# The output part of the last batch in two halves of two token tiles, with new instruction lists for the last batch

**Trace summary.** One profiled execution on the slowest core, in us unless ns is written; L12 is line 12 of the kernel. 1 busy time (PEld: TensorE's weight loads), 2 busy tenths in 40 slices (PEclk: granted clock), 3 DMA queues, 4 the chain that ended last, 5 costly groups with the idle time before them and its releaser, 6 DMA issues.

```text
span 1969.5 us, 41524 instructions
## 1 busy us (share of the span) xinstructions
PE 1841.2 (93%) x12508; PEld 1309.0 (66%) x12508; DVE 1598.7 (81%) x5214; ACT 900.4 (46%) x1816; POOL 1102.8 (56%) x788
## 2 busy tenths in 40 slices
PE   9578899999999999999999999999999999999986
PEld 3134667676776767676776767676676767677765
DVE  6969978888888978888887978888897888888762
ACT  1115454454535454454645554453645444453532
POOL 3424747464655746564665746565664746465471
PEclk9769999999999999999999999999999999999998
DMA  4523223232322323232223323232222322232110
GB/s 138 174 93 89 63 75 117 73 88 69 105 64 82 88 73 106 73 95 73 85 64 99 89 73 106 62 95 83 76 74 73 116 73 88 70 106 67 40 65 22
DMA packets 129154, 165.44 MB, mean 84 GB/s; under 512 B 9821, under 2 KB 90718, under 8 KB 129028
## 3 DMA queue, kind: packets, MB, share of 16 engines
q1 hardware_dynamic: 129034, 164.29, 28.6%
HBM read 127.85 MB, written 36.41 MB: 83 GB/s over the span
## 4 chain that ended last, share of the span: by engine, by line
PE 59%; DVE 20%; issue 14%; ACT 3%; DMA 1%; DVEq 1%; POOL 1%; SPq 1%; ACTq 0%; POOLq 0%
PE ps L738 11%; PE ps L729 11%; PE ps L679 8%; PE ps L696 4%; PE ps L579 4%; PE ps L602 3%; PE ps L636 3%; DVE nmax L994 3%; PE ps L711 3%; PE ps L589 3%; PE ps L652 2%; PE ps L632 2%; DVE ps L994 2%; DVE st L916 2%; DVE slot L1061 1%
## 5 line engine op out<-in xcount | busy, mean ns | idle before, releaser
L1132 POOL TENSOR_TENSOR Pr<-Pr,Tz 128x768 f32<-128x768 f32 (+2 forms) x384 | 477.9, 1273 | 243.7 <-ACT Pr L802 242.7
L994 DVE CUSTOM_DVE_ANT_0 ps<-ps,future 128x512 f32<-128x512 f32 (+3 forms) x1024 | 474.9, 517 | 52.7 <-issue 52.4
L802 ACT ACTIVATE Pr<-ps 128x384 f32<-128x384 f32 x512 | 243.0, 489 | 370.0 <-PE ps L636 367.1
L729 PE MATMUL ps<-catT,w 128*128 128x256 f32 x1024 | 237.3, 380 | 0.7 <-ACT catT L867 0.7
L602 PE MATMUL ps<-KS,QS 108*128 108x512 bf16 (+3 forms) x1024 | 217.2, 303 | 21.0 <-DVE nmax L994 14.7
L738 PE MATMUL ps<-w,gT 128*128 128x256 f32 x1024 | 233.0, 381 | 0.9 <-ACT gT L878 0.9
L791 ACT ACTIVATE ps<-ps 128x512 f32<-128x512 f32 x256 | 150.5, 588 | 132.4 <-PE ps L632 130.2
L1024 DVE SCALAR_TENSOR_TENSOR Pr<-ps,Tz 128x512 f32<-128x512 f32 x256 | 175.0, 684 | 41.3 <-ACT ps L791 37.9
L738 PEld LDWEIGHTS ps<-w,gT 128*128 128x128 f32 x1024 | 190.9, 190 | 25.8 <-ACT gT L878 1.3
L729 PEld LDWEIGHTS ps<-catT,w 128*128 128x128 f32 x1024 | 189.7, 190 | 26.7 <-ACT catT L867 1.0
L696 PE MATMUL ps<-wdT,hqT 128*128 128x256 f32 x768 | 178.2, 381 | 0.7 <-ACT hqT L843 0.7
(11 more groups left out here) (213 smaller groups left out, 3247.9 us busy)
## 6 DMA issues: line engine op xcount, KB each, us to landing
Tz<-kernel_rows SPq DMA_DIRECT2D x128, 512.0 KB, 3.8
KS<-k_parts SPq DMA_DIRECT2D x32, 384.0 KB
QS<-q_parts SPq DMA_DIRECT2D x64, 192.0 KB
hY<-in_x SPq DMA_DIRECT2D x20, 512.0 KB, 4.8
xn<-in_x SPq DMA_DIRECT2D x16, 512.0 KB, 3.6
out<-y SPq DMA_DIRECT2D x16, 512.0 KB, 3.0
q_parts<-q_sp SPq DMA_DIRECT2D x16, 384.0 KB, 3.3
k_parts<-k_sp SPq DMA_DIRECT2D x16, 384.0 KB, 2.4
```

What stands on the lines that cost most here:

```text
L729: ins = mm(dst[:, i * n:(i + 1) * n], w1[:, c, f * P:(f + 1) * P], catT[:, c, hf * n:(hf + 1) * n], start=c == 0, stop=c == KD - 1)
L802: inc(af(Pr[:, p % 4, e, at:at + wd], src[:, 0:wd], ACT.Exp), "a_exp")
L994: ins = v.tensor_tensor_reduce(o, o, future[:, S - n:S], -1.0, 3e38, ALU.add, ALU.min, nmax[:, 2 * pl + e, it:it + 1])
L1132: ins = g.tensor_tensor(a, a, Tz[:, p % 2, :, P * j:P * j + PAST[j]], ALU.mult)
```

**Timings so far.**

| | us |
|---|---|
| median of 3 executions | 1970.54 |
| lowest, highest | 1969.98, 1972.34 |
| the profiled execution, its own time | 1971.34 |
| span of the profiled execution | 1969.5 |

**Reference program.**

```python
x = L0_attn_x                       # (16, 512, 256) float32: B, S, D
xn = layernorm(x)
# attention: 16 heads of 16, causal, with a positional kernel made per batch and head
v = xn @ v_w + v_b
scores = take(causal_kern, doff) + qm + km + MIX * (qc @ kc.T) / sqrt(CR)
ctx = softmax(where(causal, scores, -1e9)) @ v
attn_out = ctx @ out_w + out_b
h = ln(xn + attn_out, ln1_g, ln1_b)
ffn = gelu(h @ ffn_w1 + ffn_b1) @ ffn_w2 + ffn_b2          # 256 -> 1024 -> 256
s = ln(h + ffn, ln2_g, ln2_b)
# gate: FP4-quantised gated network, 256 -> 704 -> 256
g = silu(fp4_linear(silu(fp4_linear(xn, w_gate)) * fp4_linear(xn, w_up), w_down))
out = x + s * g
```

**Modification.** In the tail, layer norm 1, the transposes, their copy to SBUF, the addition of the second bias, layer norm 2, the gate product, the addition of x and the store are each done for two token tiles at a time, half 0 (tiles 0 and 1) and half 1 (tiles 2 and 3). The two copies of the transposed h (one for each 128 features) become one copy for each half. x for the last addition is loaded into xn, not into hY, as soon as xnb has been made from xn. The counts on which the engines wait follow. The feed-forward's matmuls and Gelus are the same, with hT.1 between f1.0.2 and f1.0.3. The lists of the end part are laid out anew on all engines but SP in the "last" section too: on DVE hr.3 moves from behind ctxt.3 to behind muld.7.0 and lnc2 goes ahead of dn.1; on ACT gscopy goes ahead of the tail's f1.0.0; on POOL ln2 goes behind mul.7; on PE, DVE and ACT many of the earlier steps of the last batch change places. The lists of the head and of the middle batches stay.

The lists are cut here to the lines in which the tail stands; all else is whole.

```diff
--- before.py
+++ after.py
@@ -201,56 +201,58 @@
     end=dict(
         sync="""
             last:T.0 last:load.1 last:T.1 last:T.2 last:T.3 last:mio.1 last:T.4 last:T.5 last:T.6 last:T.7 last:fin
-            tail:fin
+            tail:xr tail:fin.0 tail:fin.1
         """,
         gpsimd="""
...
-            last:mul.3 last:hq.2 last:mul.4 last:hr.2 last:mul.5 last:hq.3 last:ln2 last:mul.6 last:mul.7 last:fin
-            last:hr.3 tail:ln1 tail:lnb1 tail:ln2 tail:fin
...
+            last:mul.3 last:hq.2 last:mul.4 last:hr.2 last:mul.5 last:hq.3 last:mul.6 last:mul.7 last:ln2 last:fin
+            last:hr.3 tail:ln1.0 tail:ln1.1 tail:lnb1.0 tail:lnb1.1 tail:ln2.0 tail:fin.0 tail:ln2.1 tail:fin.1
         """,
         vector="""
...
-            last:ln2 last:muld.7.0 last:muld.7.1 last:dn.1 last:dn.2 last:ctxt.1 last:lnc2 last:lnb2 last:ctxt.2
-            last:ctxt.3 last:hr.3 tail:out.0 tail:out.1 tail:ln1 tail:lnc1 tail:lnb1 last:dn.3 tail:f2.0 tail:f2.1
-            tail:f2.2 tail:f2.3 tail:ln2 tail:lnc2 tail:lnb2
...
+            last:ln2 last:muld.7.0 last:hr.3 last:muld.7.1 last:lnc2 last:dn.1 last:dn.2 last:ctxt.1 last:lnb2
+            last:ctxt.2 last:ctxt.3 tail:out.0 tail:ln1.0 tail:out.1 tail:lnc1.0 tail:lnb1.0 tail:ln1.1 tail:lnc1.1
+            last:dn.3 tail:lnb1.1 tail:f2.0 tail:f2.1 tail:ln2.0 tail:lnc2.0 tail:lnb2.0 tail:f2.2 tail:f2.3
+            tail:ln2.1 tail:lnc2.1 tail:lnb2.1
         """,
         tensor="""
...
-            last:sc.7.4 last:sc.7.5 last:dn.2 last:pv.2 last:pv.3 last:ctxt.2 last:ctxt.3 tail:cT tail:out.0
-            tail:out.1 last:tr.3.0 last:tr.3.1 last:dn.3 tail:hT tail:f1.0.0 tail:f1.0.1 tail:f1.0.2 tail:f1.0.3
-            tail:f1.1.0 tail:f2.0 tail:f2.1 tail:f1.1.1 tail:f1.1.2 tail:f1.1.3 tail:f2.2 tail:f2.3
...
+            last:sc.7.3 last:sc.7.4 last:sc.7.5 last:dn.2 last:pv.2 last:pv.3 last:ctxt.2 last:ctxt.3 tail:cT
+            tail:out.0 tail:out.1 last:tr.3.0 last:tr.3.1 last:dn.3 tail:hT.0 tail:f1.0.0 tail:f1.0.1 tail:f1.0.2
+            tail:hT.1 tail:f1.0.3 tail:f1.1.0 tail:f2.0 tail:f2.1 tail:f1.1.1 tail:f1.1.2 tail:f1.1.3 tail:f2.2
+            tail:f2.3
         """,
         scalar="""
...
-            last:tr.2.0 last:tr.2.1 last:sc.7.4 last:sc.7.5 last:dn.1 last:dn.2 last:ctxe.2 last:ctxe.3 tail:cT
-            last:tr.3.0 last:tr.3.1 tail:hT last:dn.3 tail:f1.0.0 tail:f1.0.1 tail:f1.0.2 tail:f1.0.3 tail:f1.1.0
-            tail:f1.1.1 tail:f1.1.2 tail:f1.1.3 tail:gscopy
...
+            last:tr.2.1 last:sc.7.3 last:sc.7.4 last:sc.7.5 last:dn.1 last:dn.2 last:ctxe.2 last:ctxe.3 tail:cT
+            last:tr.3.0 last:tr.3.1 tail:hT.0 last:dn.3 tail:gscopy tail:f1.0.0 tail:f1.0.1 tail:f1.0.2 tail:hT.1
+            tail:f1.0.3 tail:f1.1.0 tail:f1.1.1 tail:f1.1.2 tail:f1.1.3
         """,
     ),
@@ -294,6 +296,8 @@
 
 def c_uses(s):
 
+    if s[0] == "hT" and len(s) == 2:
+        return [s]
     n = {"cT": 2, "xqT": 2, "hT": 2, "gu": 2}.get(s[0], 1 if s[0] in ("pv", "ctxt", "out", "tr", "dn", "f1", "f2") else 0)
     return [s + (i,) for i in range(n)]
 
@@ -542,6 +546,13 @@
                     r = rows_d[b, 2 * p:2 * p + 2, :]
                     src = bass.AP(tensor=r.tensor, offset=r.offset, ap=[[1, P], [ROW, 2], [1, S]])
                     sp.dma_start(Tz[:, p % 2], src).then_inc(d_T[p % 2].sem, 16)
+                elif k == "xr":
+                    E["g_xnb"].wait(sp, b - 1)
+                    sp.dma_start(xn[:], x_b[b - 1]).then_inc(d_xr.sem, 16)
+                elif k == "fin" and which == "tail":
+                    tt = slice(2 * s[1], 2 * s[1] + 2)
+                    E["g_fin"].wait(sp, b - 1, s[1])
+                    sp.dma_start(out_b_[b - 1][:, tt, :], y2[:, tt, :]).then_inc(d_out.sem, 16)
                 elif k == "fin":
                     E["g_hb2"].wait(sp, b - 1)
                     E["pe_hT"].wait(sp, b - 1)
@@ -711,6 +722,15 @@
                             ins = mm(dst[:, i * D:(i + 1) * D], catT[:, c, t * P:(t + 1) * P], ow[:, c, :],
                                      start=c == 0, stop=c == KD - 1)
                     inc(ins, "pe_out")
+                elif k == "hT" and which == "tail":
+                    hf, n = s[1], S // 2
+                    E["v_h"].wait(pe, b - 1, hf)
+                    dst = c_bank(s)
+                    for c in range(KD):
+                        for i in range(2):
+                            ins = nc.tensor.transpose(dst[:, c * n + i * P:c * n + (i + 1) * P],
+                                                      hY[:, 2 * hf + i, c * P:(c + 1) * P], ident[:])
+                    inc(ins, "pe_hT")
                 elif k == "hT":
                     E["v_h"].wait(pe, b - 1, 0)
                     for c in range(KD):
@@ -720,7 +740,7 @@
                         inc(ins, "pe_hT")
                 elif k == "f1":
                     _, hf, u = s
-                    E["a_hT"].wait(pe, b - 1)
+                    E["a_hT"].wait(pe, b - 1, hf if which == "tail" else 1)
                     dst = c_bank(s + (0,))
                     n = S // 2
                     for i in range(2):
@@ -860,6 +880,12 @@
                         if which != "tail":
                             E["pe_xqT"].wait(act, b)
                         inc(af(catT[:, c, :], bank(c_plan, s + (c,)), ACT.Copy), "a_cT")
+                elif k == "hT" and which == "tail":
+                    hf, n = s[1], S // 2
+                    E["pe_hT"].wait(act, b - 1, hf)
+                    E["pe_out"].wait(act, b - 1, hf)
+                    inc(af(catT[:, :, hf * n:(hf + 1) * n], bank(c_plan, s).rearrange("p (c n) -> p c n", c=KD), ACT.Copy),
+                        "a_hT")
                 elif k == "hT":
                     for c in range(KD):
                         E["pe_hT"].wait(act, b - 1, c)
@@ -908,32 +934,40 @@
                     E[name].wait(dve, bb_, k)
                     inc(v.tensor_tensor(z, z, m, ALU.subtract), name)
 
-            def layernorm_statistics(y, i, ready):
-
-                for t in range(T):
+            def tokens_of(i, s):
+
+                if which == "tail":
+                    return 2 * i + s[1], range(2 * s[1], 2 * s[1] + 2)
+                return i, range(T)
+
+            def layernorm_statistics(y, i, s, ready):
+                k, ts = tokens_of(i, s)
+                tt = slice(ts[0], ts[-1] + 1)
+                for t in ts:
                     if t in ready:
                         E[ready[t][0]].wait(dve, b - 1, ready[t][1])
                     ins = v.bn_stats(st[:, t, :], y[:, t, :])
                 inc(ins, "v_bn")
-                E["v_bn"].wait(dve, b - 1, i)
-                v.tensor_copy(ve[:], st[:, :, 0])
-                for t in range(T):
+                E["v_bn"].wait(dve, b - 1, k)
+                v.tensor_copy(ve[:, tt], st[:, tt, 0])
+                for t in ts:
                     ins = v.bn_aggr(mv[:, t, :], st[:, t, :])
                 inc(ins, "v_ag")
-                E["v_ag"].wait(dve, b - 1, i)
-                inc(v.tensor_scalar(ve[:], mv[:, :, 1], EPS, None, ALU.add), "v_ve")
-
-            def layernorm_center(y, g, i):
-
-                E["v_ve"].wait(dve, b - 1, i)
-                for t in range(T):
+                E["v_ag"].wait(dve, b - 1, k)
+                inc(v.tensor_scalar(ve[:, tt], mv[:, tt, 1], EPS, None, ALU.add), "v_ve")
+
+            def layernorm_center(y, g, i, s):
+                k, ts = tokens_of(i, s)
+                E["v_ve"].wait(dve, b - 1, k)
+                for t in ts:
                     ins = v.scalar_tensor_tensor(y[:, t, :], y[:, t, :], mv[:, t, 0:1], g[:], ALU.subtract, ALU.mult)
                 inc(ins, "v_c")
 
-            def layernorm_finish(y, beta, i):
-                E["v_c"].wait(dve, b - 1, i)
-                E["g_rstd"].wait(dve, b - 1, i)
-                for t in range(T):
+            def layernorm_finish(y, beta, i, s):
+                k, ts = tokens_of(i, s)
+                E["v_c"].wait(dve, b - 1, k)
+                E["g_rstd"].wait(dve, b - 1, k)
+                for t in ts:
                     ins = v.scalar_tensor_tensor(y[:, t, :], y[:, t, :], rstd[:, t:t + 1], beta[:], ALU.mult, ALU.add)
                 inc(ins, "v_h")
 
@@ -1092,22 +1126,22 @@
                     inc(v.tensor_tensor(hY[:, tt, :], bank(c_plan, s + (0,)).rearrange("p (t d) -> p t d", t=2),
                                         xnb[:, tt, :], ALU.add), "v_y")
                 elif k == "ln1":
-                    layernorm_statistics(hY, 0, {0: ("v_y", 0), 2: ("v_y", 1)})
+                    layernorm_statistics(hY, 0, s, {0: ("v_y", 0), 2: ("v_y", 1)})
                 elif k == "lnc1":
-                    layernorm_center(hY, row["ln1_g"], 0)
+                    layernorm_center(hY, row["ln1_g"], 0, s)
                 elif k == "lnb1":
-                    layernorm_finish(hY, row["ln1_b"], 0)
+                    layernorm_finish(hY, row["ln1_b"], 0, s)
```

(68 more changed lines are left out.)

18 lines of the change are left out of this document (3 added, 15 removed).

**Outcome.** Change in run time: -0.48%.

| | before | changed |
|---|---|---|
| median, us | 1971.44 (6 executions) | 1962.21 (6 executions) |
| lowest, highest | 1969.98, 1974.41 | 1959.96, 1962.96 |
| the profiled execution, its own time | 1971.34 | 1959.96 |
| its span | 1969.5 | 1958.2 |

The ratio is 0.9952 with a 95% interval of 0.9941 to 0.9963: 9.2 us by the medians.

The account below looks back on a forecast made before the run. The kernel's end was taken as one serial path: about 5 us saved after the feed-forward, 1.7 ahead of it, zero from the new lists; 1970.5 less 6.7 gives 1963.8 us, range 1959.5 to 1967.3.

Parts of the forecast that it names:

- what follows the feed-forward: From the last f2 matmul to the kernel's end, 14.1 us before: halving the work left there saves together about 5 us.
- what leads to it: Layer norm 1 and gate tile before the feed-forward: f1 near 1924.0 instead of 1926.28; 1.7 us stay after added transposes.
- the new order of the last batch's steps: Last batch, PE busy 94.4 of 100 us: new lists put at zero, plus or minus 2.5 us.
- DVE's centring: Layer norm 2 after the last f2 matmul: centring takes 1.70 us for four tiles; two save about 0.8 us.
- GpSimd's two large operations: After the last f2 matmul: the two GpSimd operations of 2.34 us halve, 2.3 us saved.
- The reciprocal root: Layer norm 2 on GpSimd, about 1.0 us: then ends after the centring and keeps 0.2 us of its saving.
- the store's issue to the end: Last stretch of the kernel, 3.4 us: half the bytes may save 0.3 us.
- the statistics: Layer norm 2 after the last f2 matmul: the statistics lose some 0.9 us.
- half 0 of h: Ahead of the feed-forward: ready near 1921 where all of h was ready at 1924.4; the gain not all kept.
- the last gate tile: Ahead of the feed-forward: still binds PE; with hr.3 earlier on DVE it comes about 1.6 us earlier, hT.0 near 1922.7.
- The second group of transposes: Transposes of half 1 between the f1 matmuls: add 0.55 us.

**Why the prediction was right, and which of its terms were off.**

The prediction said that the end of the kernel is a serial path, that the halves take 5.0 us out of what follows the feed-forward and 1.7 us out of what leads to it, and that the new order of the last batch's steps is worth nothing: 6.7 us, 1963.8 us. Measured were 1962.21 against 1971.44 us, 9.2 us, inside the range of 1959.5 to 1967.3. The mechanism was right behind and ahead of the feed-forward; the new order was put at nothing and was worth 1.9 us in its stage, which the 2.5 us allowed for it covered.

**The main cause.** Behind the last f2 matmul nothing overlaps, and there the work for four token tiles became work for two. That stretch took 14.14 to 14.20 us in the four kernels that keep it whole and 8.79 to 8.86 us in the five that have it in halves, whatever their lists: 5.3 us of the 9.4 by which the end of the kernel got shorter. With the halves alone, under the old lists, the kernel ran at 0.9970 of the time before; with the new lists alone at 1.0000; with both at 0.9952. The intervals of the first and the last just overlap (0.9957 to 0.9982 and 0.9941 to 0.9963), so what the lists add to the halves is seen in the profiles and is not certain in the time.

**After the feed-forward: 5.0 predicted, 5.3 measured.** The terms were right in kind. DVE's centring fell from 1.70 to 0.91 us, each of GpSimd's two large operations from 2.34 to 1.26. The terms written down add up to 4.9, and some small ones were off. The reciprocal root, taken as unchanged at 1.02 us, took 0.71 for two columns, and so ended ahead of the centring and kept nothing of the gain. From the store's issue to the end went from 3.4 to 2.6 us where 0.3 less was put down. On the other side the statistics lost 0.78 us and not 0.9, and GpSimd's two operations 2.15 and not 2.3, by the starts of the operations.

**Ahead of the feed-forward: 1.7 predicted, 2.2 measured (2.67 won, 0.44 given back by the second group of transposes).** The prediction said that half 0 of h would be early and that the last gate tile would then bind TensorE. So it was: half 0 was ready 8.23 us behind the context transposes, and the transposes of h, behind the gate tile's down projection in TensorE's list, started at 9.66, as that ended. The term that was too small is how much earlier the gate tile would come: 1.6 us predicted, 1.87 measured (its down projection starts 6.97 us behind the context transposes and not 8.84). The second group of transposes cost 0.44 us where 0.55 was put down.

Both moves are needed for this. Before, this stretch and the feed-forward took 42.70 us together, at clock 1.00. With an early gate tile and layer norm 1 whole they took 42.70 again, once idle time was filled so that the clock stayed at 1.00. With the halves and a late gate tile they took 43.35 us under the old lists and 44.15 with only DVE's part of that tile put back; in both the clock fell in this stretch. Without what that cost (1.1 and 1.7 us by the same steps at clock 1.00) they would be some 42.3 and 42.5, which is an estimate. With both moves they took 40.47. In the measured time the place of that one step of DVE does not show: 1962.35 us with it put back, 1962.21 without.

**The new lists: zero predicted, 1.9 us measured in their own stage.** This is the term that was missed, though the allowance of 2.5 us held it. The reasoning was that TensorE is busy 94.4 of 100 us there, so that no order can gain much. The matmuls and their number are the same, but their busy time fell from 91.17 to 89.56 us, which is 1.6 of the 1.9. In the kernel before, TensorE waited four times within 3.5 us, 2.14 us in all, mostly for banks of scores that ScalarE and VectorE had not yet freed and 0.28 us for layer norm 1 of the batch before. The granted clock then went to 0.50 (1.2 GHz) for some 3 us, and the matmuls behind, which had no slack, ran at half speed. The dip came in all three profiled kernels that have the old order of TensorE's steps there and in none of the six that have another. With only the first score steps put ahead of a group of gate matmuls on TensorE and ScalarE, and two steps of DVE moved, the stage took 95.48 us instead of 97.20; with DVE's two moves alone it took 97.18. The Trainium skill says in "TensorE: Matmul & The Clock Gate", section "Part 1: The HAM clock gate", that the slow clock is the default and that activity lifts it; this trace agrees, with 0.50 behind the stretch of waits and 1.00 again some 3 us later under load.

**What the prediction left out altogether: the clock in the tail.** A gate tile that is early while layer norm 1 is still whole makes TensorE idle for 2 us in one piece, and the feed-forward behind it took 31.85 and 31.51 us instead of 29.08. With 14 extra transposes of the identity matrix in that gap it took 29.08 again, at clock 1.00. This is why the new lists alone were worth nothing, and why taking layer norm 1 whole again cost 5.1 us of the profile and not 2.2: 2.2 by itself, at equal clock, and 2.9 by the clock that was lost. In the changed kernel's profiled execution the clock stayed at 1.00 through the last batch's tail.

**What stays open.** The clock's dips are partly chance: the 16 matmuls of the output projection, behind waits of nearly the same length (0.74 and 0.69 us), took 3.72 us in the kernel before and 6.25 in the one with the halves under the old lists, whose TensorE steps are the same up to there, and the down projection of the gate tile took 2.86 and 4.54 us behind equal waits of 1.67 and 1.66 us. Each kernel has one profile, so how often each dip comes is not known; what ties the dip in the attention stage to TensorE's old order is three profiles that have both and six that have neither. The Trainium skill says in the same section that the same kernel sees a different number of slow matmuls from run to run, there at the kernel's start; no kernel was profiled twice here, and what these profiles show is the like for equal steps late in two kernels. Of the 1.9 us of the lists it was shown that the order of scores and gate matmuls can bring them, not that no other of the many moves would.

**What to carry to other kernels.**

What stands behind the last matmul of a program is paid in full; splitting it so that half is done while TensorE still works saved 5.3 of 14.1 us here, and the halves can be priced from the durations of the whole. When an order of steps is judged, count TensorE's idle time by where it lies as well as by its sum: here a stretch of 2 us of waiting cost another 2.4 to 2.8 us in the feed-forward behind it. Shortening one input of a wait (here the gate tile) without the other (layer norm 1) can make the kernel no faster, by moving idle time into one piece.

**What the runs showed of the hardware that was not expected.**

- TensorE's granted clock went to 0.50 behind 1.97 us without any matmul (the new lists with the tail whole), and behind a stretch of 3.5 us in which TensorE was busy for 1.77 us (by the busy time from 1828.5 to 1832.0 in the kernel before). With 14 transposes of the identity matrix in the like gap of the kernel with only the end halved, 1.69 us of work, it stayed at 1.00.
- Two VectorE operations on SBUF (tensor_scalar on 128 x 704 values) that take 0.53 and 0.52 us elsewhere took 2.55 us in the kernel before and 2.70 us with DVE's part of the last gate tile put back, where they began just behind the start of a GpSimd addition of 2.51 and 2.34 us on SBUF, and they ended 0.4 us behind it. The Trainium skill says in "SBUF — State Buffer", section "Who interferes with whom", that the two engines' shared port pair is an exclusive lock; the trace agrees, since the delay is the rest of GpSimd's operation.
- GpSimd's power of 128 x 2 values took 0.71 us against 1.02 for 128 x 4, and a store of 256 KB landed 2.2 us behind its issue against 3.0 for 512 KB.
